# A megakernel's five instruction orders replaced by another sequence of the same steps

## The diff under test

The strings of all five engines are replaced; no step, tile, buffer or semaphore is added or removed, each string holds the same number of each letter, and the first part of each is kept (about a tenth). In four places the `values` steps of both sequences stand next to each other in TensorE's string. In the tail, TensorE has steps of F (block 6) between the last steps of G (block 7), where before they all stand ahead of those. TensorE's and GpSimd's strings, the others being cut:

```diff
     POOL: (
-        "ZZZIZIIIZKZIIIIIIUVVKUVIUVUIIZIIZIXUVIIIUUKUVXVVIIIXIXIFFITTTTKFSSFSISIIFIFIIXFXFFTFTTTFSSSSIIFKIFFX"
-        "IIXFIFFFFFTTTTFSSISSIIFFIXFIFTFKIFXFTTTFFISFSSSIFIKIXFFFTFFFTTFFTIFSSXSSFXFFKFFFTTFXFTFTSSFSSFXFFFFF"
-        "FXFFFFGFFFGFGFGFGGFGFGGG"),
+        "ZZZIZIIIZKZIIIIIIUVVKUVIUVUIIZZIIIXIXIIUVVUUVUIVIIKXIIFXFTITTTFSFSSSIIFIFIKFXIIFFXFTTTTFSSSSIIFIFFXI"
+        "IFFIFKFTTTFFTFSSXISSIIFFIFXFIKFFITTTTFFFISFSSSIIXFXIFFFFKXFFTTFFTTIFSSSSFXFFKFFFTFXFTTFTSSFSSXFFFFFF"
+        "XFFFFGFFFFFGFGGFGGFGFGGG"),
...
     TENSOR: (
-        "MMMMMMMIMIIIIIKMIKIVIUVVUUIVUVUIVUVUIVUKVVUVIUKIUVIVUUVVIUUIUXUIVXVUUVIVUIUAVUABAIUBBVAAVBIAABUVBBVA"
-        "BIBTSABAISBATXABSTXFSTKFFTFFDFSKCFFDFDCFDFCDFTFTCFTFCTFSIDTSIDTSFDSFITDFCSTITSDSTIFCFTDFCIFSCTFFSTCF"
-        "FCTXSDFFTXSCFFTKSCFFDSTCDKCTCDFCTIDFFCTSDFSDTFSFSDIDSCDFFFICFSDCFSDITFCSITCFFFCSTFIDCTFFFDFXSFFFTXFF"
-        "FTFSTFFTSKSTDCCDKDFCFDFCFDTCITCSDFSISFFDFTDFSFDICSDTFSFFTFCSIFTFCFSFTICFFFTSCITDCFXFDSCTFXFTFDSFKSTC"
-        "FDTFSFDFFCFKCTDCITDFFDCIDFCFSTSSDTSIDFCDSFFDISFFFSCDTFCFFTSFICFTCFSIDTFCXFFFCTFFSFFTFXSTFDFFSTFFFFFC"
-        "STDCDKDFCFFCFTCKCTSDFSTDSFFSDFFFCSTTCFSFFSFCTFCSFFSTCFFTXFSTCFXDSFFDFCDFSCFDFFSDTFFTCDFCFDFCTKTCDDFC"
-        "FSFFSTSDSTDCFSDTFFDFSFCFSDCKFCSTDFFFCDXFFCXFFCFFCFDFFFFCFFCDFCDFCFDCFFFDDDCFDCDFCDFFCDDCDDCFDCFFFFDF"
-        "DCDFFFFFFGFGGGGGFFFFGGGFFFFGGFGGGFGFGGFFFGFGGGFGGGGGGGGFFFFGGGG"),
+        "MMMMMMMIMIIIIIKMIKIVIUVVUUIVUVUIVUVUIVUKVUUIKVUIVUIVUVUUIVVIXUUVXIVUUIVVUIUAVUABIAUVBBAAVUBVBAIABBVI"
+        "BABATSIBATBSABXASXTSFTKFFFFSTFDKCFFDFDCFDFCDFTFTCFTFCTFSIDTSISDTFSDFFDITSCTTFSIDCSTIFFCSFCTFCSDITFCF"
+        "STFXFFDTXSTFFCTSKCFFDTSCDKCTDCFITCDFFCTSDFSTDFSFSIDSDCFFDISCDFFSCFFSCITDCFFTFIFDSCTFFITFFXFTFFXSCFFT"
+        "FDFSTFFTSKTCSDDCKDFCFDFCFTCIDTCSDFSITSFDFSFDFFDSITDFFFSTFCFTFIFCFSFISCTFCFDCITSCFFFDSXFTFFXFSTFFCTDK"
+        "SFTCSDTCFFDCKTDCITDFFDCIFDCFSITSSDTSDFCDSFFSDFCFFDSCTIFFFSFCFTCFIDSFTCIFFSFFTXDSCTFFFXFFTFFTFFTFSTCF"
+        "FSDDCKDCFFCFFTCKCDTSFSTDSFFDSFFFSCTSTFFFCTSFFCSFCFTFSCTFSXFCFXTFDFSDFFFDSFCDFFSDCCTFDCFTFFCTKTDCFFCD"
+        "DSFFSTDSSDTCFSDTFFCSFFFCKSDTFCSFFCFDFXCFDFXFCFFDFCDFFFFCFFCDCFDFCFDCFFFDDCDFDDCFDCFFCDDCDDCFDCFFDFFF"
+        "DCDFFFFFGFFGGGGGFFFFGGGFFGGFFFFFFFFGGGGGFGGFGGGGGGGGGGGFGGFFFGG"),
 }
```

More of the change, by code:

```diff
@@ L237 @@
     SYNC: (
-        "IUWWIWIWIKKWWIKIWWZIIUXWIWIWKIXSTKSFDIICKISTKXSIDCFIFIKTSXSIDCFKIKFITXSSKDCIFFKKTXSSICFIKDFSTXSCFDFK"
+        "IUWWIWIWIKKWWIIWWKIIXWUWIIZWIKKSXTFDSKCIIITXKKSFSIDCFIIITXSSFDCKFKIITKSXKSDFCIFSTXSIICFKDFKTXSSKCFDF"
         "XCDFFGFG"),
     POOL: (
-        "ZZZIZIIIZKZIIIIIIUVVKUVIUVUIIZIIZIXUVIIIUUKUVXVVIIIXIXIFFITTTTKFSSFSISIIFIFIIXFXFFTFTTTFSSSSIIFKIFFX"
-        "IIXFIFFFFFTTTTFSSISSIIFFIXFIFTFKIFXFTTTFFISFSSSIFIKIXFFFTFFFTTFFTIFSSXSSFXFFKFFFTTFXFTFTSSFSSFXFFFFF"
-        "FXFFFFGFFFGFGFGFGGFGFGGG"),
+        "ZZZIZIIIZKZIIIIIIUVVKUVIUVUIIZZIIIXIXIIUVVUUVUIVIIKXIIFXFTITTTFSFSSSIIFIFIKFXIIFFXFTTTTFSSSSIIFIFFXI"
@@ L244 @@
+        "IFFIFKFTTTFFTFSSXISSIIFFIFXFIKFFITTTTFFFISFSSSIIXFXIFFFFKXFFTTFFTTIFSSSSFXFFKFFFTFXFTTFTSSFSSXFFFFFF"
+        "XFFFFGFFFFFGFGGFGGFGFGGG"),
     SCALAR: (
-        "WWIWWZIIWKWIIKIWIWUVIVKUVUVUIKVWWIUVIUIIUWUVXKVIWXIUIUVUVWUAVBAIBIVABWABTSBWASIITABXTSXSTFTKFFSFFKDF"
-        "TTTCTISDTSFDSFDSTIDTSCITFSTDCFCITCSTICSFFXTDTSXCFSKTSTTFKICTSDSFSFSDDCFDSFFCDCITSITCSCFTDFTICSIXDFFT"
-        "SXTTSFTFKSTFTCISDFSDSFTDSFIDKSDFTFCTSFCITCCTSFCFITISDXTFSCXFTDSTKTSFFTIFKDCSTSISDSDFDSDCFFITSCFTFCTD"
@@ L248 @@
-        "CFSTCIIFXFTSTSCFXFTSFTDFSTFKTCSFSTSSFDFTCSFCTFSFCCSTKCTSXTFFSDXSDCFDFDDTSTFFDTTFCKSSSTSFSCDFFCTDSCFF"
-        "CDFCXDXCFFDFFDFDCFCFCDCCDDCDDFDCFFDFFGGFGFGFGGFFGGFFGGFGGG"),
-    VECTOR: (
[L251 to L255, removed]
@@ L256 @@
-    TENSOR: (
-        "MMMMMMMIMIIIIIKMIKIVIUVVUUIVUVUIVUVUIVUKVVUVIUKIUVIVUUVVIUUIUXUIVXVUUVIVUIUAVUABAIUBBVAAVBIAABUVBBVA"
-        "BIBTSABAISBATXABSTXFSTKFFTFFDFSKCFFDFDCFDFCDFTFTCFTFCTFSIDTSIDTSFDSFITDFCSTITSDSTIFCFTDFCIFSCTFFSTCF"
-        "FCTXSDFFTXSCFFTKSCFFDSTCDKCTCDFCTIDFFCTSDFSDTFSFSDIDSCDFFFICFSDCFSDITFCSITCFFFCSTFIDCTFFFDFXSFFFTXFF"
-        "FTFSTFFTSKSTDCCDKDFCFDFCFDTCITCSDFSISFFDFTDFSFDICSDTFSFFTFCSIFTFCFSFTICFFFTSCITDCFXFDSCTFXFTFDSFKSTC"
-        "FDTFSFDFFCFKCTDCITDFFDCIDFCFSTSSDTSIDFCDSFFDISFFFSCDTFCFFTSFICFTCFSIDTFCXFFFCTFFSFFTFXSTFDFFSTFFFFFC"
-        "STDCDKDFCFFCFTCKCTSDFSTDSFFSDFFFCSTTCFSFFSFCTFCSFFSTCFFTXFSTCFXDSFFDFCDFSCFDFFSDTFFTCDFCFDFCTKTCDDFC"
-        "FSFFSTSDSTDCFSDTFFDFSFCFSDCKFCSTDFFFCDXFFCXFFCFFCFDFFFFCFFCDFCDFCFDCFFFDDDCFDCDFCDFFCDDCDDCFDCFFFFDF"
-        "DCDFFFFFFGFGGGGGFFFFGGGFFFFGGFGGGFGFGGFFFGFGGGFGGGGGGGGFFFFGGGG"),
+        "WWIWWZIIWKWIIKIWIWUVIVKUVUVUIKIWUWVIUVIIUVWXWIUXIVUIVUUVUAVBWKABIVIBAWBASTBWATSIBAITXSXSTFKFFTSFFFDT"
@@ new lines @@
+        "KTTCTSIDSTFSDFSDDTITCSTICSFTFCDCSTCIISFTXFSDTXTSFCKTTSTFICTSSFFDSSDSDCFDFDCFSCKTCISTIDCFFTTISIXFFTXS"
+        "TDFFTSCTKTSFTICSDFSSDSTDFFDSIFDTFTCFITSCCTCSFFCISDIKFXTFSXTTSDCKTFSTFTIFDCSTSSDSDFSDCFFDCTISDFCFTICF"
+        "KTCSSTIIFSFXCTFSXDFTTTFFTSFKTCSFSTSDSFTFSCKFTFFSCCTCSTSCXFFSTXDFDSFDCDSDTFFTTKDFTCSSTSSFSCTFCFCSDFCF"
+        "CFDXXCDFFDDFFDFDCFCFCDCCDDCDDFDFFCDFFFGGGFGFGGFFFFGGGGFGGG"),
+    VECTOR: (
+        "IIWWIWIIWIIWIIWIKIWIVIUVIWUIVUIVUKIKIWUWIVKUIVUIVUIXVIUXIVXUIWVIXUIVWIAUBIAUIBAVWBAVUIBVIWXTSBWABXAT"
+        "SABXFSTFXSFTFKFFDCDDCDFCICKIIITFITITTSITSIISTFXSTXSDXFCSXDSCICKFDFCDFCKDCFCTDITDFFFTIISISFSTIXTISTXF"
+        "TDCXIFSIXSFCDSKDDCCKDCDCFFCDFITFIFTFFITTISTFISSTIXFSTXCSXFDIXSICSDCKDCFDCKDCDITDCIFFTFITFIFSFFSTSXTI"
+        "FISTXDSCTFXSFXCDSCFDDCDCKCFFCFDTFDKFTFFTTSTSFSXTSXXSTFCXSSCFCCCDFCCDKDDFFDFDTFDFTSFFSTSXKXFXCXCFCCCF"
+        "CDCDFDDDDDFFFCFFDCFDFCDGGGGFGGFFGGFGGFG"),
```

## The computation

```python
x = x + _L0_attn_ref(_layernorm(x), ...)             # q, latent k/v, rope, causal softmax, out
x = x + _L0_xattn_ref(_layernorm(x), ctx, ctx, ...)  # w1..w4, b1..b4, softmax
x = x + _L0_ffn_ref(_layernorm(x), ...)              # shared expert + top 2 of 8, silu(gate) * up, down
```

## Where the time went without the edit

| | |
|---|---|
| median of 3 runs | 440.71 us (440.47 to 440.95) |
| span of the profiled execution, slowest core (core 5) | 439.3 us |
| spans of all cores | 433.5 to 439.3 us |
| granted TensorE clock, mean of the dies | 0.988 and 0.984 of full |
| busy: PE, DVE, ACT, POOL | 399.7, 338.1, 240.6, 218.6 us |
| share of the DMA queue q1 | 29.2% |
| PE in the chain that ended last | 56% |

### One profiled run, no edit

How to read it: one execution, slowest core, us unless ns; L and a number is a source line. 1 busy time by engine, 2 the same in 40 slices (tenths; PEclk the granted TensorE clock), 3 DMA queues, 4 the chain that set the end, 5 groups by cost and what they waited for, 6 DMA issues and landing times.

```text
span 439.3 us, 12187 instructions; the slowest of 8 cores (433.5 to 439.3 us)
## 1 busy us (share of the span) xinstructions
PE 399.7 (91%) x4854; PEld 342.2 (78%) x4854; DVE 338.1 (77%) x831; ACT 240.6 (55%) x489; POOL 218.6 (50%) x234
## 2 busy tenths in 40 slices
PE   5378878988999999999999989899999999988996
PEld 5258767766788878998889878788888788867885
DVE  4558799999778998879889888479875966676432
ACT  3435646864597457662776377444775554442331
POOL 6628567330577526644456444464157215402574
PEclk9788989999999999999999999999999999999999
DMA  7555344613422123221431123222510041002201
GB/s 191 140 156 153 91 143 131 172 46 86 151 65 66 44 57 132 63 64 46 114 121 45 42 62 107 53 77 84 148 36 14 28 129 41 1 26 98 98 1 48
DMA packets 43592, 37.03 MB, mean 84 GB/s; under 512 B 5392, under 2 KB 40592, under 8 KB 42512
## 3 DMA queue, kind: packets, MB, share of 16 engines
q1 hardware_dynamic: 43536, 36.26, 29.2%
HBM read 21.38 MB, written 2.16 MB: 54 GB/s over the span
## 4 chain that ended last, share of the span: by engine, by line
PE 56%; DVE 22%; DMA 7%; issue 5%; POOL 4%; ACT 3%; SPq 2%; POOLq 0%; DVEq 0%; ACTq 0%
PE gate_up_bank L1262 15%; PE down_bank L1262 9%; PE score_bank L1439 9%; PE setup_bank L1262 7%; PE out_bank L1467 5%; PE out_bank L1262 3%; DMA x_halves<-in_wide 2%; DVE top_prompt L1177 2%; DVE top_score L1177 2%; PE out_bank L1475 2%; DVE rotary_parts L1101 2%; DMA coef_rows<-coef_scratch_ffn 2%; SPq L673 2%; DVE wide_lo L993 1%; POOL hidden L827 1%
## 5 line engine op out<-in xcount | busy, mean ns | idle before, releaser
L1177 DVE TENSOR_REDUCE top_score<-score_bank 128x4 f32<-128x512 f32 x102 | 68.6, 684 | 17.3 <-PE score_bank L1439 16.4
L950 ACT ACTIVATE probs<-score_bank 128x512 f32<-128x512 f32 x102 | 60.1, 597 | 32.4 <-PE score_bank L1439 30.4
L1262 PE MATMUL gate_up_bank<-xT_hi_ffn,wide_hi 128*128 128x256 f16 x280 | 76.4, 273 | 0.4 <-DVE gated L1232 0.4
L1262 PE MATMUL gate_up_bank<-xT_hi_ffn,wide_lo 128*128 128x256 f16 x280 | 76.3, 272 | 0.0
L1262 PE MATMUL gate_up_bank<-xT_lo_ffn,wide_hi 128*128 128x256 f16 x280 | 76.2, 272 | 0.0
L833 POOL TENSOR_TENSOR hidden_lo<-hidden,hidden_hi 128x512 f16<-128x512 f32 x35 | 40.6, 1160 | 64.9 <-ACT hidden_hi L986 64.8
L827 POOL TENSOR_TENSOR hidden<-hidden,coef_rows 128x512 f32<-128x512 f32 x28 | 35.8, 1277 | 45.9 <-DVE hidden L1239 35.9
L800 POOL TENSOR_SCALAR_AFFINE_SELECT probs<-probs 128x512 f32<-128x512 f32 x64 | 42.0, 666 | 26.2 <-ACT probs L950 25.9
L811 POOL TENSOR_TENSOR rotary_parts<-rotary_parts 128x512 f32<-128x512 f32 x16 | 20.3, 1269 | 30.1 <-DVE rotary_parts L1101 30.1
L956 ACT COPY outT<-out_bank 128x512 f32<-128x512 f32 x32 | 18.7, 584 | 27.7 <-PE out_bank L1467 27.4
L931 ACT CAST score_bank<-causal_bf 128x512 f32<-128x512 bf16 x48 | 28.1, 590 | 8.7 <-DVE top_score L1177 8.5
(11 more groups left out here) (285 smaller groups left out, 1193.5 us busy)
## 6 DMA issues: line engine op xcount, KB each, us to landing
coef_rows<-coef_scratch_ffn SPq DMA_DIRECT2D x7, 1024.0 KB, 5.9
x_in<-in_x SPq DMA_DIRECT2D x8, 256.0 KB, 3.4
ctxT_in<-in_ctxT SPq DMA_DIRECT2D x16, 128.0 KB, 3.1
x_again<-in_x SPq DMA_DIRECT2D x8, 256.0 KB, 3.0
q_packed_selfo<-self_qk_hi SPq DMA_DIRECT2D x64, 32.0 KB
k_packed_selfo<-self_qk_hi SPq DMA_DIRECT2D x32, 64.0 KB, 2.4
k_packed_crosso<-cross_qk_hi SPq DMA_DIRECT2D x32, 64.0 KB, 2.9
q_packed_crosso<-cross_qk_hi SPq DMA_DIRECT2D x32, 64.0 KB, 2.4
```

The costliest lines, as they stand in the source:

```text
L950: nc.scalar.activation(probs[s][:, g * HG:(g + 1) * HG, :], bank[:, :].rearrange("p (h q) -> p h q", h=HG), ACT.Exp, scale=SCORE_SCALE).th ...
L1177: nc.vector.reduce_max((top_prompt if b in PROMPT[z] else top_score)[s][:, heads:heads + HG], bank[:, :].rearrange("p (h k) -> p h k", h=H ...
L1262: last = mm(dst, a, b, start=(n == 1 and not opened), stop=(closes and n == 3 * len(pairs)), skip_group_check=True)
```

## Timing with the edit

The kernel now needs 1.6% more time.

The new sequence takes 448.19 us (median of 4 runs, 446.58 to 449.89) where the kernel before takes 440.83 us (440.47 to 441.49): ratio 1.0158, 95% interval 1.0121 to 1.0194. It is slower by 7.4 us. The profiled execution of it was one of the shorter ones, 446.58 us, with a span of 444.8 us. In a few executions further down the cores of one die ran at a lower clock and the kernel took 33 to 48 us longer: the ratios leave them out, the medians count them.

A forecast was written before the change was run, and what follows sets the result against it. The prediction took TensorE to bound the kernel; gains of 1.5 (middle) + 1.0 (values) + 0.5 (tail) = 3.0 us at best, halved for new waits, gave 440.7 - 1.5 = 439.2 us, range 434.5 to 443.5.

The forecast's parts named there:

- TensorE bounds this kernel, so a new sequence can only take out its idle time or add to it.: Whole kernel: TensorE is busy 399.72 of 439.30 us, so reordering can only remove its 39.6 us of idle or add to it.
- the first 50 us: Opening: it holds 17.2 us of TensorE's idle, and most of that stretch is kept, so this idle was left out.
- Nothing else is removed: every product, copy and transfer stays.: Whole kernel: all the work stays, so only TensorE's idle time, 39.6 us in all, can change.
- The middle gives back a tenth of its 18.7 us of idle, 1.5 us.: Between the first 50 us and last 14.3 us: a new order takes out a tenth of 18.7 us idle, about 1.5 us.
- Values products side by side give 0.8 to 1.5 us.: Four places in TensorE's order: each saves one entry, perhaps one exit, of 0.19 us; 0.8 to 1.5 us, summed as 1.0.
- The end is a serial chain of 8 us that no order shortens.: Tail, from GpSimd's scaling of the last pair at 431.13 us to the store's end at 439.3: no order shortens it.
- The 0.5 us forecast ahead of it: Tail: held back F steps fill TensorE's waits and bring the last G gate and up products forward; about 0.5 us gained.
- The strongest other side: new waits in some twenty places for ScalarE and VectorE, 444 us.: Banks or probs tiles needed before VectorE releases them: TensorE waits 0.2 us in some twenty more places, about 444 us; slower 0.28.

## Looking back

### Why the prediction was wrong

**The main cause.** In the opening, between 40 us and the first turn of the expert coefficients, VectorE bounds the kernel: before, it is busy 60.74 of 64.63 us. The new sequence takes 64.36 us for as many VectorE instructions (155), since it puts some of them beside GpSimd instructions that hold them up, and it reaches that point of the work 4.0 us later (at 104.63 and 108.60 us in a core whose TensorE clock did not fall in between; medians of all cores 106.3 and 110.3). The largest one is the normalisation of block 2's input, 2.83 us beside two fills of GpSimd where it had taken 0.73. With the old order up to 104 us and the new one behind it the kernel took 442.7 us, with the new order up to 108 us and the old one behind it 446.8; the kernel before took 441.7 beside them. With nothing but those fills set beside that normalisation, and one weight split moved, in the old sequence, it took 444.8 us beside the same 441.7. With GpSimd made to wait for the normalisation in the new sequence it took 446.5 instead of 448.2; these two are not clear of one another by their intervals, but in a core whose clock did not fall in the stretch the turn came 1.5 us earlier. In such a core the stretch was 64.63 us long with 60.74 us of VectorE work before, 68.60 with 64.36 in the new kernel, 67.06 with 63.23 when the fills were set beside the normalisation in the old sequence, and 67.11 with 62.97 when they were held back in the new one: 3.8 to 4.2 us more than VectorE's work each time, so its length follows that work.

- *"TensorE bounds this kernel, so a new sequence can only take out its idle time or add to it."* This step failed. As a sum over the span it is right: TensorE's idle time rose from 39.6 to 43.1 us in the slowest core. As a reading of what sets the time it is wrong up to 105 us. The prediction set the first 50 us aside as mostly kept, which was right, for the strings part at 44 to 47 us; but it counted the next 55 us among those where TensorE sets the pace, and there the weight splits come on top of VectorE's other steps. The windows of the kernel before said so: VectorE was busy 24.43 of the 25 us from 50 to 75 us and 24.00 of the next 25.
- *"Nothing else is removed: every product, copy and transfer stays."* The steps did stay, their durations did not. VectorE's busy time rose from 338.1 to 344.1 us over the span of the slowest core with the same 831 instructions (336.1 to 340.0 us in all cores before, 343.0 to 344.1 after), and the sum had no term for it.
- *The middle gives back a tenth of its 18.7 us of idle, 1.5 us.* It was an estimate without a row behind it, and a tenth of 18.7 is 1.9, not 1.5. Behind the opening the new order is 1.0 us slower (442.7 against 441.7), not faster.
- *Values products side by side give 0.8 to 1.5 us.* Mis-sized, and real: a single values step takes 1.01 us to the start of the next step, and three of the four pairs 1.89 instead of 2.02 (the first is followed by a wait of 0.75 us for the copy of its result), so four pairs give 0.5 us. TensorE's idle time with no reason shown ahead of these products did not fall, 2.3 us in 12 places and 2.6 in 13.
- *The end is a serial chain of 8 us that no order shortens.* Right: 8.2 and 8.1 us. The 0.5 us forecast ahead of it did not come: in core 7 GpSimd's scaling steps come 2.0 us late at 405 us and 2.0 at the last of them, 431 us.
- *The strongest other side: new waits in some twenty places for ScalarE and VectorE, 444 us.* The direction and the engine were right, and the mechanism was another: not steps that come too early for a busy engine, but a busy engine that got slower. And the price was too low, 444 us where 448.2 was measured; the two terms below that come with the clock are 2.0 of these 4 us.

**The rest of the 7.4 us.** Two terms come with TensorE's clock. Over all cores of four runs of the new kernel a core's span is 2.9 us longer for each hundredth that its mean granted clock is lower; the mean clock was 0.9822, and 0.9861 in twelve runs of the kernel before. That is 0.0039 x 290 = 1.1 us. At an equal clock of 0.988 the same fits give 441.3 and 436.6 us, so the sequence itself costs 4.7 us. The time is the slowest core's, and that one lies 3.5 us above the mean of the cores where it lay 2.6 above it: 0.9 us. Together 4.7 + 1.1 + 0.9 = 6.7 us, of 6.8 between the means of those runs (448.2 and 441.5 us). The fits are rough (the slope is 2.5 for the kernel before), and that the clock falls because of the idle time is argued, not isolated. In the profiled runs the clock fell between 40 us and the coefficients in two of eight cores before and in five of eight after. In one of these, core 3, TensorE was busy 5.43 of 7.00 us at full clock, and then the clock fell to half, 1.2 GHz, for most of the next 8 us; but in core 7 TensorE was busy 5.11 of the same 7.00 us, and its clock did not fall. Core 3, in which it had also fallen for 3.4 us at 68 us, reached the coefficients at 111.8 us, core 7 at 108.6. The windows of core 3 (length, busy us of PE, PEld, DVE, ACT and POOL, PE clock, DMA share, GB/s), and then the first of them for core 7:

```profile
88.00:95.00 7.00, 5.43 (x97) 4.34 (x89) 6.86 (x18) 5.42 (x12) 3.30 (x3) 1.00 0.24 63
95.00:103.00 8.00, 6.20 (x33) 3.99 (x31) 5.15 (x15) 3.02 (x7) 1.75 (x2) 0.57 0.35 96
...
88.00:95.00 7.00, 5.11 (x62) 3.77 (x55) 6.85 (x20) 4.88 (x11) 3.29 (x3) 1.00 0.25 65
```

**What explains the stretching.** The Trainium skill, page "SBUF — State Buffer", section "Who interferes with whom", says that VectorE and GpSimd share a pair of SBUF ports, that a `tensor_scalar` in a two-port mode takes the pair and then one engine blocks the other for a whole instruction, and that `tensor_reduce` never contends. The traces agree: of 4.1 us by which VectorE's steps in the opening of core 7 are stretched, 3.6 are in `tensor_scalar` steps (2.51 us for one half of the normalisation, 0.40 alone), and the reductions of the scores kept 0.68 us beside GpSimd's masks, though these also read PSUM and not SBUF. The rest is in a weight split and in a subtraction of two SBUF tensors (0.73 us instead of 0.42). That it is this port, and not another cause of the same coincidence, no run separates.

**Left open.** Of the 4.0 us in the opening of core 7 the held fills give 1.5 back. Of the 2.5 us that remain, 1.7 are on balance VectorE steps that still take longer than before: the variance of block 3's moments (0.6 us), the normalisation of its input (0.6), one of the feed-forward layer's input (0.3) and a subtraction in the latent (0.3) above all, while two weight splits take 0.3 less. With two weight splits moved as well, which cleared the first of these, other steps of VectorE met other steps of GpSimd (a split took 1.77 us instead of 1.21), and nothing more was gained that could be measured: 445.5 us against 446.5, and the turn at 109.1 us in the median core against 108.9. That all of the 2.5 us would go if no step met another is not shown. Nor is the cause of the 1 us lost behind the opening.

### What to carry to other kernels

Ask for each stretch which engine is busy nearly all of it before calling one engine the bound of a kernel: an average of 91% for TensorE hid 60 us in which VectorE set the pace at 94%. A reordering leaves the instructions as they are and still changes their durations, so look at what each VectorE step between SBUF tensors will meet on GpSimd; fills of GpSimd that may go anywhere belong beside VectorE's reads of PSUM (the division of the heads took 0.42 us beside a fill and without one), and a wait that keeps them off a normalisation can bring the work behind it forward, here by 1.5 us. A step moved away from one such meeting can end up in another. Compare two sequences at equal points of the work, and cut and splice them there, before looking for causes.

### What the runs showed of the hardware

- A VectorE `tensor_scalar` over 128x256 f32 in SBUF took 0.40 us alone and 2.51 us when it began 0.33 us into a GpSimd fill of 1.80 us with a second of 0.95 us behind it: it was held through both, and ended 0.15 us after the second. With three fills around a pair of them (7.09 to 10.81 us) the pair took 3.78 us: the first was again held through two fills and ended 0.15 us after the second of them, the other was held to the end of the third, which itself took 1.09 us instead of 0.95.
- It goes the other way too: GpSimd's inverse deviation over 128x2 elements took 1.6 us beside a weight split of VectorE, 0.70 us otherwise. Its subtraction of rotated parts over 128x512 took 2.14 us beside the same split, 1.15 us otherwise.
- TensorE's clock has two levels in the records, 0.5 and 1.0 of full, and a core that falls to the lower one more often than its neighbour with the same program ends microseconds later: in one execution of the new kernel seven cores ended at 440.8 to 443.8 us and one, at a mean clock of 0.968, at 448.2. So falls in single cores cost more in the slowest core, which is the kernel's time, than in the median one.
